# Routers of a macaron block: inverse root by ScalarE and Newton's step in place of GpSimd's power, choice and places in one step, the bias as one matmul

## The edit

POOL's power is gone. ACT computes exp(-0.5 ln(v)) in two dependent activations, and DVE refines it by one Newton step of three dependent operations. ACT alone now copies both halves of the transposed group out of PSUM. The pipeline is one step shorter: the choice, the places and the entries of a group are all made in the same step, with the statistics of group g+2 between them. The differences from the best logit serve the choice and the softmax alike. Some pairs of small DVE operations become one. The bias of the projection, high and low fp16 part, is one matmul with two rows instead of two with one row, and from group 3 on three dummy matmuls come before a transpose instead of eight.

```diff
 (POOL)
-            def root(g):
-                pool.wait_ge(ve_ready, g + 1)
-                pool.tensor_tensor(line[g % ROOT_BUFS][:, :, 0], ve[g % 2][:, :], c["power"][:, :],
-                                   ALU.pow).then_inc(rstd_ready, 1)
             def step(g):
...
                 send(g, 0)
-                if exists(g + 3):
-                    root(g + 3)
                 send(g, 1)
 (ACT)
             def keep(g):
...
-                act.activation(xnT[g % 2][:, 0, :], psT[0][:, :], ACT.Copy).then_inc(kept0, 1)
+                for k in range(KD):
+                    ins = act.activation(xnT[g % 2][:, k, :], psT[k][:, :], ACT.Copy)
+                ins.then_inc(kept, 1)
+            def roots(g):
+                act.wait_ge(ve_ready, g + 1)
+                act.activation(root[g % 2][:, :], ve[g % 2][:, :], ACT.Ln).then_inc(log_ready, 1)
+                act.wait_ge(log_ready, g + 1)
+                act.activation(root[g % 2][:, :], root[g % 2][:, :], ACT.Exp, scale=-0.5).then_inc(rstd_ready, 1)
             def step(g):
-                attention_high(g + 4) ; keep(g + 2) ; weights_high(g + 2) ; exponentials(g + 1) ; normalise(g + 3)
+                attention_high(g + 3) ; keep(g + 1) ; exponentials(g) ; roots(g + 2) ; weights_high(g + 1) ; normalise(g + 2)
 (PE)
-                    for h in two:
-                        pe.matmul(out, one_row[:, :], bout[:, h, :], start=(h == 0), stop=False)
+                    pe.matmul(out, one_row[:, :], bout[:, :], start=True, stop=False)
...
-                    stir(psT[0][:, :], STIR)
+                    stir(psT[0][:, :], STIR if g < 3 else STIR_LATER)      # 8 and 3
             def step(g):
-                turn_attention(g + 4) ; turn(g + 2) ; project(g + 4) ; places(g + 1) ; score(g + 2) ; copy_high(g + 2)
+                turn_attention(g + 3) ; turn(g + 1) ; places(g) ; project(g + 3) ; score(g + 1) ; copy_high(g + 1)
 (DVE)
             def shifts(g):
...
+                link(dve.tensor_tensor(near[b][:, :], ve[b][:, :], root[b][:, :], ALU.mult))
+                link(dve.scalar_tensor_tensor(near[b][:, :], near[b][:, :], -0.5, root[b][:, :], ALU.mult, ALU.mult))
+                link(dve.scalar_tensor_tensor(line[g % ROOT_BUFS][:, :, 0], near[b][:, :], 1.5, root[b][:, :],
+                                              ALU.add, ALU.mult))
...
-            def keep(g):
...
-                dve.tensor_copy(xnT[g % 2][:, 1, :], psT[1][:, :]).then_inc(kept1, 1)
             def step(g):
-                enter(g) ; statistics(g + 3) ; attention_low(g + 4) ; choose(g + 1) ; shifts(g + 3) ; keep(g + 2)
-                weights_low(g + 1) ; add_projection(g + 4)
+                choose(g) ; attention_low(g + 3) ; statistics(g + 2) ; enter(g) ; shifts(g + 2)
+                weights_low(g) ; add_projection(g + 3)
```

More of the change, by code:

```diff
@@ L139 @@
 STIR_FIRST, STIR, STIR_FFN = 12, 8, 32
+STIR_LATER = 3
 X_BUFS, XN_BUFS, W_BUFS, ROOT_BUFS = 4, 2, 3, 4
@@ L186, in router_phase @@
     ve = [m.sb(f"ve{b}", [P, GROUP]) for b in two]
+    root = [m.sb(f"root{b}", [P, GROUP]) for b in two]
+    near = [m.sb(f"near{b}", [P, GROUP]) for b in two]
     line = [m.sb(f"line{b}", [P, GROUP, 2]) for b in range(ROOT_BUFS)]
@@ L191, in router_phase @@
     keymax = m.sb("keymax", [P, GROUP])
-    pick = [[m.sb(f"pick{b}{k}", [P, GROUP, EXPERTS]) for k in two] for b in two]
+    pick = [m.sb(f"pick{b}", [P, 2, GROUP, EXPERTS]) for b in two]
     rest = m.sb("rest", [P, GROUP, EXPERTS])
@@ L215, in router_phase @@
         m.sem("stats_ready"), m.sem("mean_ready"), m.sem("ve_ready"), m.sem("rstd_ready"), m.sem("shift_ready"))
-    xn_ready, turned, kept0, kept1 = m.sem("xn_ready"), m.sem("turned"), m.sem("kept0"), m.sem("kept1")
+    xn_ready, turned, kept = m.sem("xn_ready"), m.sem("turned"), m.sem("kept")
     logits_ready, exp_in, exp_out = m.sem("logits_ready"), m.sem("exp_in"), m.sem("exp_out")
@@ L219, in router_phase @@
     choosing, entering, tables = m.sem("choosing"), m.sem("entering"), m.sem("tables")
+    refined, log_ready = m.sem("refined"), m.sem("log_ready")
     counts_i = m.sb("counts_i", [1, EXPERTS], I32)
@@ L247, in router_phase @@
         wout = m.sb("wout", [P, 2, KD, D], FP16)
-        bout32 = m.sb("bout32", [1, D])
-        bout = m.sb("bout", [1, 2, D], FP16)
-        one_row = m.sb("one_row", [1, P], FP16)
+        bout32 = m.sb("bout32", [2, D])
+        bout_hi = m.sb("bout_hi", [2, D], FP16)
+        bout_lo = m.sb("bout_lo", [2, D], FP16)
+        bout = m.sb("bout", [2, D], FP16)
+        row = m.sb("row", [2, 2])
+        one_row = m.sb("one_row", [2, P], FP16)
         psA = [m.ps(f"psA{k}") for k in range(KD)]
@@ L255, in router_phase @@
         wout_in, wout_hi, wout_lo = m.sem("wout_in"), m.sem("wout_hi"), m.sem("wout_lo")
+        bias_rows = m.sem("bias_rows")
         WOUT_LOADS = 2 * PAIRS + 1
@@ L395, in _ @@
                 pool.memset(one_row[:, :], 1.0).then_inc(start, 1)
+                pool.iota(row[:, 0:1], pattern=[[0, 1]], base=0, channel_multiplier=1,
+                          allow_small_or_imprecise_dtypes=True).then_inc(start, 1)
+                pool.iota(row[:, 1:2], pattern=[[0, 1]], base=1, channel_multiplier=-1,
+                          allow_small_or_imprecise_dtypes=True).then_inc(start, 1)
             for done in spent:
                 pool.sem_clear(done)
-            def root(g):
-                pool.wait_ge(ve_ready, g + 1)
-                pool.tensor_tensor(line[g % ROOT_BUFS][:, :, 0], ve[g % 2][:, :], c["power"][:, :],
-                                   ALU.pow).then_inc(rstd_ready, 1)
             def send(g, k):
@@ L415, in step @@
             def step(g):
[L416 to L419, removed]
-                if exists(g + 3):
-                    root(g + 3)
-                if exists(g):
-                    send(g, 1)
-            root(0)
+                if g == 0 and first_time:
+                    pool.wait_ge(list_filled, 16 * LIST_FILLS)
+                send(g, 0)
+                send(g, 1)
             if first_time:
@@ L432, in _ @@
                 assert fill_link.n == FILL_LINKS, fill_link.n
-                root(1)
                 set_mask(link, pool, c)
-            else:
-                root(1)
-            root(2)
             steps(0, step)
@@ L445, in _ @@
                 load_projection(act, 1)
-                act.dma_start(bout32[:, :], weights["bout"].unsqueeze(0)).then_inc(wout_in, 16)
+                act.dma_start(bout32[:, :], weights["bout"].partition_broadcast(2)).then_inc(wout_in, 16)
                 act.wait_ge(wout_in, 16 * WOUT_LOADS)
-                act.activation(bout[:, 0, :], bout32[:, :], ACT.Copy, scale=W_ATT)
+                act.activation(bout_hi[:, :], bout32[:, :], ACT.Copy, scale=W_ATT)
                 act.activation(wout[:, 0, :, :], wout32[:, :, :], ACT.Copy, scale=W_ATT).then_inc(wout_hi, 1)
@@ L483, in step @@
             def step(g):
-                if not first_time and exists(g + 4):
-                    attention_high(g + 4)
-                if exists(g + 2):
[L487 to L494, removed]
+                if not first_time and exists(g + 3):
+                    attention_high(g + 3)
+                if exists(g + 1):
+                    keep(g + 1)
+                if exists(g):
+                    exponentials(g)
+                if exists(g + 2):
+                    roots(g + 2)
+                if first_time and exists(g + 1):
+                    weights_high(g + 1)
+                if exists(g + 2):
+                    normalise(g + 2)
+            steps(3, step)
         @block.tensor
@@ L518, in project @@
                 if g == 0:
-                    pe.wait_ge(start, 4)
+                    pe.wait_ge(start, 6)
                 if g > 0:
@@ L538, in turn @@
                 if g > 0:
-                    pe.wait_ge(kept0, g)
-                    pe.wait_ge(kept1, g)
+                    pe.wait_ge(kept, g)
                 if not first_time:
-                    stir(psT[0][:, :], STIR)
+                    stir(psT[0][:, :], STIR if g < 3 else STIR_LATER)
                 pe.wait_ge(xn_ready, g + 1)
@@ L552, in score @@
                     pe.wait_ge(wr_in, 16)
-                pe.wait_ge(kept0, g + 1)
-                pe.wait_ge(kept1, g + 1)
+                pe.wait_ge(kept, g + 1)
                 if g >= 2:
@@ L595, in step @@
             def step(g):
-                if not first_time and g == -4:
+                if not first_time and g == -3:
                     stir(psA[0][:, :], STIR_FIRST)
[L598 to L603, removed]
-                if exists(g + 1):
[L605 to L610, removed]
+                if not first_time and exists(g + 3):
+                    turn_attention(g + 3)
+                if exists(g + 1):
+                    turn(g + 1)
+                if exists(g):
+                    places(g)
+                if not first_time and exists(g + 3):
+                    project(g + 3)
```

(64 more changed lines are left out.)

## The program it belongs to

```python
def ffn(x, Wr, W1, W2):                       # 8 experts, top 2, capacity 2560
    probs = softmax(xf @ Wr)
    topk_probs, topk_experts = top_k(probs, 2)
    for e in range(8):
        # tokens that chose e, with their gate, up to the capacity
        y = y.at[idx].add(g[:, None] * (relu(xe @ W1[e]) @ W2[e]))

x = x + 0.5 * ffn(layernorm(x), Wr, W1, W2)
x = x + attention(layernorm(x), ...)          # ends in  out @ Wout + bout
x = x + 0.5 * ffn(layernorm(x), Wr, W1, W2)

def layernorm(x, eps=1e-05):
    return (x - mean(x)) / sqrt(var(x) + eps)
```

## The kernel as it stood

| what | value |
|---|---|
| median of 3 runs | 2987.75 us (2983.49 to 2991.12) |
| the profiled execution's own time | 2981.7 us |
| span of its trace | 2979.9 us |
| router 1, 40 to 207 us: busy PE / DVE / ACT / POOL | 92.4 / 127.4 / 57.9 / 126.4 us of 167, granted clock 0.57 |
| router 2, 2100 to 2240 us: busy PE / DVE / ACT / POOL | 96.9 / 79.5 / 32.9 / 83.1 us of 140, granted clock 0.80 |

### Profiler output for the unedited kernel

How to read it: one execution, slowest core, us unless ns; L and a number is a source line. 1 busy time by engine, 2 the same in 40 slices (tenths; PEclk the granted TensorE clock), 3 DMA queues, 4 the chain that set the end, 5 groups by cost and what they waited for, 6 DMA issues and landing times. The chain is left out here.

```text
span 2979.9 us, 87647 instructions
## 1 busy us (share of the span) xinstructions
PE 2621.1 (88%) x27348; PEld 2231.9 (75%) x27349; DVE 1660.9 (56%) x4620; ACT 1566.4 (53%) x3494; POOL 1721.9 (58%) x1932
## 2 busy tenths in 40 slices
PE   5659999999998585788888888879859999999997
PEld 4539999989998353677777777746638998999997
DVE  7853333333332585899999999948833333333332
ACT  4424444444443463798998998933314444444443
POOL 6754444444444353688888888837744444444444
PEclk7569999999999798999999999989969999999999
DMA  8512333333333487344444444335413333333332
GB/s 263 185 62 47 50 47 49 49 48 50 49 47 52 127 215 162 90 97 92 98 91 111 91 98 98 80 117 178 158 24 52 48 50 48 48 50 48 49 49 46
DMA packets 430349, 254.38 MB, mean 85 GB/s; under 512 B 251671, under 2 KB 407960, under 8 KB 429978
## 3 DMA queue, kind: packets, MB, share of 16 engines
q1 hardware_dynamic: 364760, 179.57, 24.0%
q0 software_dynamic: 60800, 72.93, 14.8%
q10 hardware_dynamic: 4674, 0.54, 0.1%
HBM read 162.30 MB, written 98.97 MB: 88 GB/s over the span
## 5 line engine op out<-in xcount | busy, mean ns | idle before, releaser
L1174 DVE SCALAR_TENSOR_TENSOR ffn_hT<-ffn_psH,ffn_hT 128x512 f16<-128x512 f32 x544 | 376.1, 692 | 1011.2 <-ACT ffn_hT L1136 1011.2
L1070 PE MATMUL ffn_psH<-ffn_xT,const_w 128*128 128x256 f16 x6528 | 736.1, 273 | 0.0
L1084 PE MATMUL ffn_psY<-const_w,ffn_hT 128*128 x6528 | 734.9, 273 | 0.0
L1070 PEld LDWEIGHTS ffn_psH<-ffn_xT,const_w 128*128 x6528 | 639.2, 98 | 75.7 <-issue 1.3
L1084 PEld LDWEIGHTS ffn_psY<-const_w,ffn_hT 128*128 128x128 f16 x6528 | 638.7, 98 | 72.4
L1136 ACT ACTIVATE ffn_hT<-ffn_psH 128x512 f16<-128x512 f32 x544 | 324.6, 597 | 232.0 <-PE ffn_psH L1070 231.7
L1147 ACT ACTIVATE ffn_y<-ffn_psY,ffn_entry 128x256 f32<-128x256 f32 x272 | 114.2, 471 | 626.3 <-PE ffn_psY L1084 619.9
L1897 ACT ACTIVATE att_prob<-att_psS,att_shift 128x192 f32<-128x192 f32 x1024 | 347.8, 423 | 79.4 <-DVE att_probG L1961 77.9
L1683 POOL TENSOR_TENSOR att_probT<-att_prob,att_probT 128x512 f16<-128x512 f32 x320 | 370.8, 1159 | 25.6
L1017 POOL DMA_INDIRECT scratch_acc<-ffn_y,ffn_entry x136 | 218.9, 1609 | 171.8 <-ACT ffn_y L1147 148.5
L1017 POOL DMA_INDIRECT out<-ffn_y,ffn_entry x136 | 217.9, 1603 | 169.0 <-ACT ffn_y L1147 147.3
(11 more groups left out here) (193 smaller groups left out, 4279.4 us busy)
## 6 DMA issues: line engine op xcount, KB each, us to landing
att_k<-scratch_ks SPq DMA_DIRECT2D x192, 96.0 KB
route_w<-in_L_ffn_W SPq DMA_DIRECT2D x16, 1024.0 KB, 7.1
att_v<-scratch_vs SPq DMA_DIRECT2D x32, 408.0 KB, 3.4
scratch_vs<-qkv_vrow SPq DMA_DIRECT2D x16, 544.0 KB, 4.2
att_v<-scratch_vs SPq DMA_DIRECT2D x32, 272.0 KB, 3.8
att_v<-scratch_vs SPq DMA_DIRECT2D x64, 136.0 KB, 3.6
route_x<-in_L_attn_hidden_states SPq DMA_DIRECT2D x16, 512.0 KB, 8.3
scratch_acc<-in_L_attn_hidden_states SPq DMA_DIRECT2D x16, 512.0 KB
```

The lines of the kernel that those rows point to most:

```text
L1070: ins = pe.matmul(psH[f2][:, f * SLOTS:(f + 1) * SLOTS], w1[:, wh, k * FFN + col:k * FFN + col + P], xT[b][xh][:, k, :], start=(k == 0 and ...
L1084: ins = pe.matmul(psY[b][:, h * D:(h + 1) * D], hT[b][hh][:, f, h * P:(h + 1) * P], w2[:, wh, f * D:(f + 1) * D], start=(f == 0 and (wh, h ...
L1174: dve.scalar_tensor_tensor(hT[b][1][:, 2 * f2:2 * f2 + 2, :].rearrange("p f n -> p (f n)"), psH[f2][:, :], 0.0, hT[b][0][:, 2 * f2:2 * f2 ...
```

## Measured

The kernel now needs 0.63% less time.

The changed kernel takes 2966.8 us (median of 4 runs, 2965.1 to 2967.0) against 2986.1 us before, measured beside it: a ratio of 0.9937, interval 0.9925 to 0.9949, so 0.63% or about 19 us faster. The forecast was 2985 us, with a range of 2947 to 3030.

The account below looks back on a forecast made before the run. POOL was taken to bound both routers before, and the ACT chain with two table loads after: 8 us lost in router 1, 8 gained in router 2, 3 us shorter fill, nearly cancelling to 2985 us, range 2947 to 3030.

Parts of the forecast that it names:

- The bound: Both routers: POOL never stops, with eight scatters and one power, powers 11.14 us apart; DVE is right behind.
- The doubt about ACT: ACT in both routers: Ln assumed not to share a table with Exp, two loads a group, 2.6 us.
- one shared load: Both routers: one load serves Ln and Exp, about 33 us and some 3 us gained, 2952 us; chance one in four.
- its rival: Both routers: the case of one shared load, 2952 us; one chance in four.
- the three chances: Whole kernel: faster by over 0.3%, 0.43; within 0.3%, 0.27; slower, 0.30.
- the sum of the chain with the loads: Router 1: 11.6 us a group, 8 us lost; router 2, first load hidden behind DVE: 10.6 us, 8 us gained.
- the fill of the pipeline: Filling of the pipeline: one step less, some 3 us shorter.
- The way to slower: Each load stalls ACT some 0.7 us beyond 1.28, or PE's clock falls from 0.80 in router 2: 3030 us.

## Review

### Why the prediction was right, and its size was not

**The bound was right.** The prediction said that POOL, full with eight scatters and one power at 11.14 us a group, set the pace of both routers. With everything else changed and the power left on POOL, the powers stayed 11.15 us apart and the kernel took 2978.2 us, 0.16% less than before against 0.63% for the whole change; with the power gone, router 2 ran at 10.1 us a group. **The main cause of the measured 19 us is POOL's power of 1.05 us a group taken away in router 2**, where the first to last scatter fell from 175.5 to 162.4 us. The shorter pipeline and the merged operations gave 4.8 us by themselves. In the changed kernel part of that is lost again: router 1's first scatter comes at 27.9 us, at 24.3 with the power left on POOL, at 26.0 before.

**The doubt about ACT was right.** It was assumed that Ln and Exp, as compiled, don't share a table, at two loads of 1.28 us a group. The trace of the changed kernel has 64 loads of 1283 ns, one before each. They ate the gain of router 1: its scatters took 174.0 us, before 175.5, and came 1.9 us later. With Ln replaced by an activation that needs no other table, they took 163.1 us and the kernel 2951.3 us, a ratio of 0.9892. So of the 1.08%, 32 us, that the change gives without the loads 19 arrived, and the loads in router 1 hold back the other 13.

That 2951.3 lies at the 2952 us that the forecast gave for one shared load is in part luck. The forecast took off 36 us, and the runs show 32: the power was counted for 16 groups a router, 33 us in all, where a router's loop has it in 13 of its turns and gave 12.4 and 12.9 us. The kernel before was 5 us faster beside this run (2982.6 us) than the 2987.75 that the forecast started from.

The rule that the forecast set beside its rival, the Trainium skill's "ScalarE: Activation LUTs", section "Table sets: the hidden batching unit", says that a set with both exp and ln needs one load for the two. The trace doesn't agree for this program, which has two loads a group, 64 in all: that such a set exists didn't mean that it was the one loaded. Which sets the loads named no trace here shows.

**The size was off.** The forecast summed to no change, 2985 us, and the time was 2967; that it came out faster had the largest of the three chances, 0.43, but not the sum. The step that failed is the sum of the chain with the loads, 11.6 us a group in router 1 and 10.6 in router 2: it called 8 us lost in the one and 8 gained in the other. Measured were 10.96 and 10.1 us a group, and from the first to the last scatter 1.5 us gained in the one and 13.1 in the other. That is 14.6 us of the 18 by which the time missed. Against it stands the fill of the pipeline, put at 3 us shorter and 0.9 in the traces (1.9 longer in router 1, 2.8 shorter in router 2); the rest is within the scatter between executions.

For router 1 the forecast gave its sum without its links, so which link was too long isn't on record. From the end of one group's low weights to the end of the next the trace has 3.76 us on PE, 1.22 for copy and softmax, 3.05 for both loads with Ln and Exp, 0.75 for Newton and the shift, 2.27 for the low weights, in all 11.05. In router 2 the first load hid as forecast. The second costs DVE only 0.42 us a group, because DVE makes the entries of the list while it runs. So DVE's entries come 10.03 us apart, just ahead of POOL, and POOL sets the pace: without the loads router 2 took no less (162.7 us).

**The way to slower didn't come.** A load was feared to stall ACT beyond its 1.28 us. In router 1 softmax is over at 112.92, the load runs from 112.94 to 114.22, and Ln starts at 114.24. PE with fewer dummy matmuls was feared to lose its clock: with eight instead of three the kernel took 2964.8 us, the same, and the granted clock of 2040 to 2160 us was 0.93 against 0.92. From 2100 to 2160 us the clock did fall below that of the kernel before, 0.83 against 0.95, while POOL's pace stayed 10.1 us a group.

**What the forecast left out.** Where the loads stand in the order of the steps decides more than what they cost. The root on ACT with Newton's step, put alone into the old order behind the softmax, took 3072.5 us, 3% slower than before: the softmax that waits for the choice stands ahead of both loads, and DVE waits 3.3 to 3.6 us a group for the root. In the new order the statistics come after the choice, and the list entries are made while ACT loads. It isn't shown that the gain needs the new order: the old one with Ln and Exp ahead of the copy out of PSUM, where ACT stood idle, was not run.

### What to carry to other kernels

Work taken off the fullest engine pays only up to the next chain: sum that chain link by link at the durations of the trace, since half a microsecond a turn decided here between no change and 0.6%. Count the turns that really hold the removed operation, here 13 and not 16. Before a new function goes to ACT, count the table loads that the compiled program will have, and put them where the engine behind has other work; the same two loads made DVE wait 0.4 us a group in one place and over 3 us in another. If a removed operation gains in one phase and not in its twin, look for what only the twin has in the loop; here the trace shows 2.3 us of low weights on DVE and a copy on PE that closed a ring through DVE, PE and ACT, and PE's transposes in it at half clock, 1.9 us in place of 1.0 (neither was taken out by itself).

### What the hardware showed that was not expected

In the turn of router 1 shown above a table load starts 0.02 us after the activation before it ends, and the next activation starts 0.02 us after the load: a switch takes 1.3 us (112.92 to 114.24). In the whole trace every load but the first, at the program's start, begins within 0.03 us of the end of the activation before it. It doesn't wait for the input of the activation behind it either: in router 2 the load ran from 2061.43 to 2062.71 and Ln only got its input at about 2064.0. The Trainium skill ("ScalarE: Activation LUTs", "What ACT_TABLE_LOAD costs") gives 1283 ns for the load, which this trace shows to the nanosecond, and about 1380 ns of drain on top, which it doesn't show.
